# Last tile's shifted half by a TensorE product, and contractions split around the second group's transposes

## The diff under test

The shifted half of tile 5 no longer comes by DMA: TensorE multiplies the state by an identity shifted by one column (`shift_w`), and a second product with one column of the identity writes row 0 from tile 4; the result stays in a free half of `ps[4]`, and VectorE reads it there. Tiles 1 to 4 still use the transfers. The contraction of the first group goes by pieces for both tiles: pieces 0 to 2, then the second group's transposes, then pieces 3 to 5. VectorE's order is new: statistics of tiles 3 and 4 go before the last tile's `normalise_o`, `add_to_state` of tile 5 goes ahead of one more gate, the group is normalised after piece 3, and pieces 4 and 5 come after that. The remainders of the next layer's attention weights (two ops) go into the second group's loop.

```diff
+        def shifted_of(t):
+            return shifted[:, t, :] if t + 1 < T else ps[4][:, D:D + P]
...
+            sp.dma_start(shift_w[:, 1:P], ident_in[:, 0:P - 1]).then_inc(d_shift_w, 16)
...
-                for t in range(1, T):
+                for t in range(1, T - 1):
                     load_shifted(l, t)
...
                 if l + 1 < LAYERS:
+                    sp.wait_ge(x_attn, q_before(l, T - 1) + 1)
                     load_output_weights(l + 1)
...
+            def shift_last(l):
+                t = T - 1
+                pe.wait_ge(d_shift_w, 16)
+                pe.wait_ge(ones_set, 2)
+                pe.wait_ge(x_attn, q_before(l, t) + 1)
+                pe.matmul(shifted_of(t), shift_w[:, :], state[:, t, P:D], start=True, stop=True)
+                mm = pe.matmul(shifted_of(t)[0:1, :], ident[:, P - 1:P], state[:, t - 1, P:D], start=True, stop=True)
+                mm.then_inc(shifted_last, 1)
+
+            def contract_pieces(l, g, tiles, pieces):
+                for m in pieces:
+                    pe.wait_ge(hid_lo, (l * NG + g) * NM + m + 1)
+                    for j in tiles:
+                        for k, (a, b) in enumerate(HALF_SPLIT):
+                            mm = pe.matmul(output_bank(GROUPS[g][j]), (hidh, hidl)[a][0:MW[m], m, j * P:(j + 1) * P],
+                                           w2_s[b][0:MW[m], m, :], start=(m == k == 0), stop=(m == NM - 1 and k == 2))
+                        if m == NM - 1:
+                            mm.then_inc(contracted, 1)
...
                 expand(l, 0, 4)
+                shift_last(l)
                 expand(l, 0, 5)
                 pe.wait_ge(w2_split, (l + 1) * NM)
-                contract(l, 0, 0)
-                contract(l, 0, 1)
-                pe.wait_ge(x_attn, q_before(l, t) + 1)
+                pe.wait_ge(hid_lo, l * NG * NM + NM // 2)
+                contract_pieces(l, 0, (0, 1), range(NM // 2))
                 transpose_hn(l, 1)
+                contract_pieces(l, 0, (0, 1), range(NM // 2, NM))
...
                 copy_pT(l, t, 1)
+                tile_stats(l, 1, (0, 1))
                 normalise_o(l, t)
                 gate(l, 0, 0)
                 split_oT(l, t)
                 split_hid(l, 0, 0)
-                for m in (1, 2):
-                    gate(l, 0, m)
-                    split_hid(l, 0, m)
+                gate(l, 0, 1)
+                split_hid(l, 0, 1)
                 add_to_state(l, t)
-                tile_stats(l, 1, (0, 1))
-                for m in (3, 4):
-                    gate(l, 0, m)
-                    split_hid(l, 0, m)
+                gate(l, 0, 2)
+                split_hid(l, 0, 2)
                 tile_stats(l, 1, (2,))
                 group_var(l, 1)
+                gate(l, 0, 3)
+                split_hid(l, 0, 3)
+                group_apply(l, 1)
+                gate(l, 0, 4)
+                split_hid(l, 0, 4)
                 gate(l, 0, 5)
+                scale_hnT(l, 1)
                 split_hid(l, 0, 5)
-                group_apply(l, 1)
-                scale_hnT(l, 1)
                 split_hnT(l, 1)
...
-                if not last:
-                    split_attn(l + 1, 0)
-                    split_attn(l + 1, 1)
-
                 for m in range(NM):
                     gate(l, 1, m)
                     split_hid(l, 1, m)
...
                     if not last:
+                        if m < 2:
+                            split_attn(l + 1, m)
```

More of the change, by code:

```diff
@@ L185, in program @@
         NMAX = GMAX * P
-        shifted = sb("shifted", [P, T, P])
+        shifted = sb("shifted", [P, T - 1, P])
+        shift_w = sb("shift_w", [P, P])
         fst = sb("fst", [P, GMAX, 2, 6])
@@ L244, in program @@
         d_tab1 = sem("d_tab1")
-        d_shifted = [sem(f"d_shifted{t}") for t in range(T)]
+        d_shift_w, shifted_last = sems("d_shift_w shifted_last")
+        d_shifted = [sem(f"d_shifted{t}") for t in range(T - 1)]
         consts_set, vp_ones, column_zeroed, tanh_done, folded, tab_ready = sems(
@@ L258, in program @@
                           ("std_inverted", ("lnq", "lnf")), ("normed", ("lnq",))))
-        beta_added, xT_ps, xT_ready, queries_ps, xqT_ps, relu_ready, qprime_ready, attended, dense_b_set = sems(
-            "beta_added xT_ps xT_ready queries_ps xqT_ps relu_ready qprime_ready attended dense_b_set")
+        beta_added, xT_ps, xT_ready, queries_ps, xqT_ps, relu_ready, qprime_ready, attended = sems(
+            "beta_added xT_ps xT_ready queries_ps xqT_ps relu_ready qprime_ready attended")
         z_sums_ready, z_ready, att_ready, attT_ps, attT_ready, dense_done, y_centred, x1_ready, x_ready = sems(
@@ L576, in add_b2 @@
                     pool.wait_ge(hn_ready, q_before(l, t) + 1)
-                    if t + 1 < T:
+                    if t + 2 < T:
                         pool.wait_ge(d_shifted[t + 1], (l + 1) * 48)
@@ L1170, in expand @@
                     mm.then_inc(expanded, 1)
-            def contract(l, g, j):
[L1174 to L1180, removed]
+            def shift_last(l):
[15 more added lines that the diff above has]
+                            mm.then_inc(contracted, 1)
+            def contract(l, g, j):
+                contract_pieces(l, g, (j,), range(NM))
             keep_clock(15)
@@ L1264, in _ @@
             dve.memset(ones[:, :], 1.0).then_inc(ones_set, 1)
+            dve.memset(shift_w[:, 0:1], 0.0).then_inc(ones_set, 1)
             dve.memset(vp[:, :, P:KVC], 1.0).then_inc(vp_ones, 1)
@@ L1554, in tile_stats @@
                     dve.bn_stats(fst[:, j, 0, :], state[:, t, 0:P]).then_inc(ffn_stats, 1)
-                    dve.wait_ge(d_shifted[t], (l + 1) * 48)
-                    dve.bn_stats(fst[:, j, 1, :], shifted[:, t, :]).then_inc(ffn_stats, 1)
+                    dve.wait_ge(*((d_shifted[t], (l + 1) * 48) if t + 1 < T else (shifted_last, l + 1)))
+                    dve.bn_stats(fst[:, j, 1, :], shifted_of(t)).then_inc(ffn_stats, 1)
             def group_var(l, g):
@@ L1572, in group_apply @@
                                       ALU.subtract, ALU.mult)
-                    dve.tensor_scalar(hn[:, j, P:D], shifted[:, t, :], fmv[:, j, 0:1], frs[:, j:j + 1],
+                    dve.tensor_scalar(hn[:, j, P:D], shifted_of(t), fmv[:, j, 0:1], frs[:, j:j + 1],
                                       ALU.subtract, ALU.mult).then_inc(hn_ready, 1)
```

## What the kernel has to compute

```python
def shift_token(t):                       # second half of the features comes from the token before
    t1, t2 = jnp.split(t, 2, axis=-1)
    t2 = jnp.pad(t2, ((0, 0), (1, 0), (0, 0)))[:, :-1]
    return jnp.concatenate([t1, t2], axis=-1)

x = x + o @ wo                            # o: the attention's output
h = shift_token(x)
mu = h.mean(-1, keepdims=True); var = h.var(-1, keepdims=True)
h = (h - mu) / jnp.sqrt(var + 1e-05) * lg + lb
h = h @ w1 + b1                           # 256 -> 2 x 682
a, g = jnp.split(h, 2, axis=-1)
h = a * jax.nn.gelu(g, approximate=False)
x = x + h @ w2 + b2                       # 682 -> 256
```

## Baseline

| what | value |
|---|---|
| time, median of 3 runs | 295.41 us (294.9 to 295.53) |
| the profiled execution's own time | 294.9 us |
| its span, slowest core (cores 289.0 to 293.1) | 293.1 us |
| busy: PE, DVE, ACT, POOL | 88%, 73%, 56%, 44% |
| share of the chain that ended last: PE, DVE, ACT | 59%, 17%, 9% |
| first group, one gate (L1627), one remainder (L1636), DVE | 0.49 us, 0.42 us |
| from one gate's start to the next, gates 1 and 2 of the first group | 1.30 us |
| tile 5's statistics, DVE, start to the second op's end | 0.48 us |
| mean and variance of the group (L1562, L1564), start to start of the next gate | 0.47 us |
| `group_apply`, six ops (L1571, L1573), DVE | 1.62 us |
| reciprocal root on POOL (L571) | 0.86 us |
| second group, scale of both halves (L1612), DVE | 1.32 us |
| second group, one rounding (L806) ACT, one remainder (L1619) DVE | 0.50 us, 0.57 us |
| DVE idle ahead of 137.28 us (layer 0) | 1.90 us |

### Profiler output for the unedited kernel

How to read it: one execution, slowest core, us unless ns; L and a number is a source line. 1 busy time by engine, 2 the same in 40 slices (tenths; PEclk the granted TensorE clock), 3 DMA queues, 4 the chain that set the end, 5 groups by cost and what they waited for, 6 DMA issues and landing times.

```text
span 293.1 us, 5622 instructions; the slowest of 8 cores (289.0 to 293.1 us)
## 1 busy us (share of the span) xinstructions
PE 258.3 (88%) x1928; PEld 222.7 (76%) x1928; DVE 213.0 (73%) x617; ACT 163.6 (56%) x395; POOL 129.2 (44%) x134
## 2 busy tenths in 40 slices
PE   0798999779899999899977998989999989977996
PEld 0576799567587888688976988867888868967985
DVE  0468886979978788995739547678797998675561
ACT  1225862155788787857443543668797967631430
POOL 1022296435858585791051026293949484012000
PEclk9997999979999999999959999999999999997999
DMA  6999860000000000150110000530000000000101
GB/s 55 235 326 316 283 157 2 0 0 2 3 0 11 0 11 1 30 197 11 21 62 1 0 2 0 168 121 0 11 1 11 2 9 12 2 11 0 36 0 56
DMA packets 9763, 15.89 MB, mean 54 GB/s; under 512 B 1454, under 2 KB 7483, under 8 KB 9736
## 3 DMA queue, kind: packets, MB, share of 16 engines
q1 hardware_dynamic: 9592, 15.40, 18.5%
q0 software_dynamic: 144, 0.13, 0.6%
HBM read 14.35 MB, written 0.66 MB: 51 GB/s over the span
## 4 chain that ended last, share of the span: by engine, by line
PE 59%; DVE 17%; ACT 9%; issue 6%; DMA 3%; SPq 2%; POOL 2%; DVEq 0%; ACTq 0%; POOLq 0%
PE ps L1021 10%; PE ps L1168 8%; PE ps L1096 6%; PE ps L1041 6%; PE ps L1178 6%; PE ps L1079 5%; PE ps L1114 4%; PE ps L1067 4%; DVE ps L1627 3%; DMA xq<-x_seq 3%; ACT probs L733 2%; PE ps L950 2%; ACT hidh L813 2%; PE ps L974 2%; PE ps L1105 2%
## 5 line engine op out<-in xcount | busy, mean ns | idle before, releaser
L528 POOL TENSOR_TENSOR rn<-ssum,minus_half 128x8 f32<-128x8 f32 x21 | 34.5, 1641 | 56.8 <-DVE ssum L1460 56.6
L1021 PE MATMUL ps<-attn_hi_sb,xT 128*128 128x512 f32 x128 | 44.9, 406 | 0.7 <-DVE xT L1441 0.7
L733 ACT ACTIVATE probs<-probs,minus_max 128x256 f32<-128x256 f32 x80 | 39.7, 498 | 8.5 <-DVE minus_max L1522 8.5
L1522 DVE CUSTOM_DVE_ANT_0 probs<-ps,mask_sb,rn 128x256 f32<-128x256 f32 x80 | 33.8, 479 | 2.0 <-PE ps L1067 2.0
L1168 PE MATMUL ps<-hnTh,w_hi 128*114 128x256 f32 (+3 forms) x96 | 30.4, 317 | 4.2 <-DVE hnTl L1619 3.1
L1168 PE MATMUL ps<-hnTh,w_lo 128*114 128x256 f32 (+3 forms) x96 | 29.6, 309 | 0.0
L1168 PE MATMUL ps<-hnTl,w_hi 128*114 128x256 f32 (+3 forms) x96 | 29.6, 308 | 0.0
L1021 PEld LDWEIGHTS ps<-attn_hi_sb,xT 128*128 128x128 f32 x128 | 24.1, 188 | 6.9 <-issue 0.7
L1021 PE MATMUL ps<-attn_lo_sb,xT 128*128 128x512 f32 x64 | 25.2, 394 | 0.0
L1079 PE MATMUL ps<-ident,probs 128*128 128x128 f32 x160 | 23.3, 277 | 1.7 <-ACT probs L733 0.3
L1041 PE MATMUL ps<-ident,rot 128*128 128x128 f32 x132 | 20.0, 294 | 4.8 <-ACT sq L711 3.8
(11 more groups left out here) (166 smaller groups left out, 685.4 us busy)
## 6 DMA issues: line engine op xcount, KB each, us to landing
attn_w<-wqkv SPq DMA_DIRECT2D x2, 1536.0 KB, 10.8
w_flat<-w SPq DMA_DIRECT2D x2, 1364.0 KB
tab<-tables SPq DMA_DIRECT2D x2, 768.0 KB, 14.0
w_in<-w SPq DMA_DIRECT2D x2, 570.0 KB
xq<-x_seq SPq DMA_DIRECT2D x8, 128.0 KB, 7.2
attn_w<-wo SPq DMA_DIRECT2D x2, 512.0 KB, 9.9
rows<-rows SPq DMA_DIRECT2D x1, 769.0 KB, 9.3
state<-x_own SPq DMA_DIRECT2D x1, 768.0 KB, 16.2
```

Source lines behind the costliest of these rows:

```text
L528: pool.tensor_tensor(rn[:, t % 2, c], ssum[:, n % 2, c], minus_half[:, 0:H], ALU.pow).then_inc(inverted, 1)
L733: act.activation(probs[:, a, i, :], probs[:, a, i, :], ACT.Exp, scale=-1.0, bias=minus_max[:, t % 2, h:h + 1], accum_out=lsum[:, t % 2, h: ...
L1021: mm = pe.matmul(bank[:, :], xT[:, a, c, at:at + P], wqkv_s[b][:, c, i * INNER:(i + 1) * INNER], start=(c == n == 0), stop=(c == DC - 1 an ...
L1522: dve.tensor_tensor_reduce(out=probs[:, a, i, :], in0=score_of(a, i), in1=mask, scale=rn[:, t % 2, H + h:H + h + 1], scalar=-MASKED, op0=A ...
```

## Expected

TensorE's queue was taken to bound the kernel where the change acts. Of 5.8 us gained at full clock, half the clock's cost (1.7 us a layer) came off, leaving 4.1 us: 291.3 us, 289.1 to 293.6 us 8 times in 10.

## Timing with the edit

Run time went down by 1.5%.

The changed kernel is faster: the ratio of its time to that of the kernel before is 0.9845, 95% interval 0.9802 to 0.9888. On 295.4 us that is 290.8 us, 4.6 us less (3.3 to 5.9). The two undisturbed runs took 290.02 and 291.25 us; two more, 297.44 and 298.96 us, in which two cores had a mean granted clock of 0.89 to 0.90 instead of 0.97 or more, are of the slower state and left out. The profiled execution took 290.02 us.

The account below looks back on a forecast made before the run.

Parts of the forecast that it names:

- the worth of the new orders at full clock: Start of the second group's expansion: 3.5 us sooner in layer 1, 2.3 us in layer 0, together 5.8 us.
- The new order's times: Second group: normalisation ends near 147.0 us, first remainder near 151.3; layer 1's expansion starts 3.5 us sooner.
- ScalarE's roundings in layer 0: Three roundings of the next weights (2.94 us) precede the transposes' rounding; expansion starts near 153.5, 2.3 us sooner.
- The clock given back: Half clock may fall on the second group's expansion after TensorE idles 1.5 to 2 us: 1.7 us a layer, half taken.
- The product: Tile 5's shifted half needs about half a microsecond of TensorE instead of transfers.
- The weights' remainders in the loop: The next weights' remainders, moved into the loop, may hold TensorE for some tenths.

## Review

### Why the prediction was right, and where it was wrong

I forecast 291.3 us (289.1 to 293.6) and faster; 0.9845 of 295.4 us is 290.8 us. The time and the direction were right, but the sum behind them was right in part by luck. I took 5.8 us as the worth of the new orders at full clock, and 1.7 us off for a half clock that they would bring. By the cores' times the new orders were worth 2.6 us at full clock (0.3 in layer 0, 2.25 in layer 1), the product by itself another 1.9 us of clock that I had not counted, and the half clock that came back took 0.9 us: 3.6 us.

**The main cause.** TensorE now begins the second group's expansion sooner: 15.34 instead of 17.02 us after the layer's first gate in layer 0, and 13.33 instead of 16.26 us in layer 1 (medians of eight cores). The gain comes through that start, and it has two parts, order and clock. The product alone, with both engines' orders as they were, took 1.86 of the change's 3.57 us (first gate of layer 0 to the end, 151.31 to 149.45 and to 147.74), by the clock alone; by the ratio to the kernel before, which goes by the slowest core, it took 2.5 of 4.6 us. The two new orders on top of it took 2.25 us more off layer 1 (36.57 to 34.32 us from its first gate to the end) and added 0.53 us to layer 0 (112.91 to 113.44), where two cores that kept full clock took 112.54 and 112.59 us. The order first: the transposes no longer stand behind the first group's contraction, and pieces 3 to 5 of it run while VectorE and ScalarE scale, round and split the second group. No part of it gives the whole alone. With the shifted half fetched by transfers again, VectorE waited 1.73 us for them, the half clock was back in both layers, and the ratio to the kernel before was 0.9968 (0.9927 to 1.001), no gain. With the contraction whole and ahead of the transposes, TensorE stood 2.13 and 0.69 us waiting for the delayed pieces and the ratio was 1.0153 (1.0085 to 1.0221), slower. With the contraction split in the kernel before, transfers and VectorE's order left as they were, the transposes waited 2.52 us for the normalised group and the ratio was 0.9906 (0.9878 to 0.9935). Now the clock: in the kernel before it fell to half (0.50) on the contraction in seven of eight cores in layer 0 and in four in layer 1. With the product alone it stayed full on all eight in both layers, all started the expansion at 15.50 us, and the ratio was 0.9917 (0.9885 to 0.995). So 15.50 is what the old order gives at full clock. Of layer 1's 2.93 us some 0.8 is clock (16.26 to 15.50) and 2.2 is order (15.50 to 13.33), of which the split by itself gives 1.0 where the clock stays full (14.54 on two cores, in layer 0). Of layer 0's 1.68 us 1.5 is clock (17.02 to 15.50) and 0.2 is order (15.50 to 15.34).

**The new order's times: the normalisation right, the start over-priced.** I put the end of the normalisation near 147.0 us; on the profiled core it came at 146.99. I put layer 1's start of the expansion 3.5 us sooner; on the profiled core it went from 17.0 to 13.3 us after the layer's first gate, 3.7 us. But that core had half clock in the kernel before, so 1.5 of the 3.7 us (17.0 to 15.5) were clock that I had counted as order, and 2.2 us are order.

**ScalarE's roundings in layer 0: named rightly, priced too low.** I said that the next layer's three roundings (2.94 us) would stand between the last hidden piece and the second group's rounding and leave 2.3 us of gain at full clock. The profiled core showed 155.80 to 153.07, 2.7 us, but nearly all of that is its clock: at full clock the start went from 15.50 to 15.34 us after the first gate, 0.2 us. With these roundings put behind the group's own, the ratio was 0.9776 (0.9736 to 0.9817), and layer 0's expansion started at 13.32 us as layer 1's does. They cost the start 2.0 us, where I had allowed 1.2.

**The clock given back: right in kind, wrong in size and place.** I took half of 1.7 us for each layer. The 3.5 us at half clock behind that figure were near what is seen: in the kernel before the stretch at 0.50 lasted 3.4 us on six cores and 6.8 us on core 1 in layer 0, and in the changed kernel 3.4 us on four and 6.8 us on two. In layer 0 it came on six of eight cores: on the profiled one the first nine products of the expansion took 2.99 us (153.07 to 156.06), where nine at full clock take 1.6 us (9 of the 36 that took 6.38 us in layer 1), 1.4 us lost. It took 0.9 us of layer 0 by the median (113.44 beside 112.57 on the two cores without it), more than the 0.3 us that the new orders gave there at full clock (112.91 to 112.57). In layer 1 it came on none. I had TensorE idle 1.5 to 2 us ahead of both starts; it idled 1.84 us ahead of layer 0's, and not at all ahead of layer 1's; with the roundings moved the idle time and, on all eight cores, the half clock were gone. Where TensorE's idle time was shorter, 1.39 instead of 0.36 and 1.65 us with the product alone, or gone ahead of the expansion with the roundings moved, the clock stayed at 1.00 on all eight cores; that the idle time is what lowers it is not shown, since core 5 of the kernel before had the same waits and kept 1.00.

**The product: the step that failed.** I counted it only as half a microsecond of TensorE in place of transfers, which makes the early statistics possible. It does that, as the kernel with the transfers put back shows (1.73 us of waiting). But by itself it was worth 1.9 us, all of it clock, a term that my sum did not have and that made good most of what I had over-priced. That it works as filling, by the idle time that it takes from TensorE, is argued and not shown: the run also lacked the three transfers, and one load of weights came later in it. When I ran it alone I still expected nothing, since the transfers had landed before the old order asked for them; that was true and beside the point.

**The weights' remainders in the loop: right in kind.** I allowed some tenths. With both put back ahead of the loop the last gate of layer 0 came 0.3 us sooner and the ratio was 0.9856, beside 0.9845 for the change, no difference.

**What stays open.** Why the clock falls on one core and not on another with the same idle times. Core 5 of the kernel before idled 0.36 and 1.64 us like the rest and kept full clock in both layers; with the contraction split alone, two cores kept it after 2.52 us of idle time in layer 0 and had half clock in layer 1. With the product alone it came on none of eight cores in one profile; in its two further runs only mean clocks are known (0.988 and above). No run had the products beside the transfers, so whether the products, the missing transfers or the later load of the next output weights keep the clock is open. Nor was the changed kernel run with VectorE's old order alone put back, so what that order adds to product and split together is known only from the starts at full clock: 14.54 us with the split alone, 13.33 us with all three.

### What to carry to other kernels

When a product queue holds work that nothing waits for soon ahead of work that a long chain waits for, split the first and let the second pass, and look at the producers' order with it: here the split alone gave 1.3 of the 3.6 us by the cores' medians (2.8 of 4.6 us by the ratio), and the producers' new order without the split a loss. Look at the granted clock of the stretch on every core before pricing an order: a core that stayed at full clock shows what the order costs, and the others what the clock adds (15.50 and 17.02 us here). Before the next layer's preparation is put on an engine, look whether the current layer's critical operand stands behind it: here moving three roundings by one place gave 2.4 us more.

### What the runs showed of the hardware

- Two extra products (0.7 us of TensorE's queue) between two expansion pieces, in place of three transfers, made the kernel faster by 0.8% (0.9917) although nothing had waited for the transfers; TensorE stayed at 1.00 on all eight cores, where seven had been at 0.50 for a while in layer 0 and four in layer 1.
- A one-row shift of 128x128 float32 by three transfers within the core's memory landed 3.2 us after the sum it needs (1.73 us of it waited for); two products did it 1.5 us after the sum.
- VectorE and GpSimd took longer side by side than apart: VectorE's two 128x1024 remainders took 3.16 us beside GpSimd's additions against 2.35 us without them, and the additions 3.80 instead of 1.83 us. From the first start to the last end both together took 4.25 us (153.65 to 157.90), about the 4.18 us of one after the other.
